# Last units of the feed-forward part moved ahead of the last output products, on one core

## What was changed

Units 3, 4 and 5 of group 0 run in the last round, after its recurrence, ahead of the turn and the normalisation of the last quarter of the mixer's output and of the four output products; they use PSUM banks 6 and 7, 4 and 5, and 6 and 7 again. VectorE's and ScalarE's parts of them move accordingly. The second load of x starts when the last bank of the recurrence is full, and not after the output products. TensorE makes unit 0 of group g+1 ahead of the down products of group g, and the other five behind them; VectorE still multiplies unit 0 only after those down products have read its target.

```diff
--- before.py
+++ after.py
@@ -37,6 +37,7 @@
 SCALE_AT = {3: 0, 5: 1, 7: 2}
 GATE_AT = {4: 0, 6: 1}
 AHEAD = {0: 0, 1: 6, 2: 0}
+LATE = {3: 6, 4: 4, 5: 6}
 PROJ_AT = {(1, 1): 1, (2, 0): 2, (2, 1): 3, (3, 0): 4, (3, 1): 5, (4, 0): 6, (4, 1): 7}
 OUT_AT = {(1, 0): 0, (1, 1): 1, (2, 1): 2, (3, 1): 3}
 Z_AT = {(4, 1): (0,), (5, 0): (1,), (5, 1): (2,)}
@@ -356,7 +357,7 @@
             n = ROUNDS - GU // SLICE
             sp.dma_start(flat(vs)[:, 0:n * SLICE].rearrange("p (s n) -> p s n", n=SLICE), slices[:, GU // SLICE:, :]
                          ).then_inc(s["ld_fd"], 16)
-            wait_read(sp, last, "end", 3)
+            wait_full(sp, last, "vn", NC * BB - 1)
             sp.dma_start(x_res[0], xv[:, 0:8, :]).then_inc(s["x_again"], 16)
             sp.dma_start(x_res[1], xv[:, 8:16, :]).then_inc(s["x_again"], 16)
             for t in range(NT):
@@ -667,6 +668,10 @@
                 if R.nxt:
                     begin(R.following(), last=R)
                 else:
+                    for f in LATE:
+                        pe.wait_ge(s["ff_h"], f - 1)
+                        for j in range(2):
+                            gate_up(f, f, 0, j, LATE[f])
                     turn_back(R, 3)
                     for t in range(4):
                         outputs(R, "end", R, t)
@@ -676,12 +681,15 @@
 
             wait_read(pe, Round(HQK - 1, 1, nxt=False), "end", 3)
             pe.wait_ge(s["ld_fd"], 16)
+            def unit(g, f):
+                n = g * FT + f
+                pe.wait_ge(s["ff_h"], n - 1)
+                for j in range(2):
+                    gate_up(n, f, g, j, (n % 2) * 2)
+
             for g in range(B):
-                for f in range(len(AHEAD) if g == 0 else 0, FT):
-                    n = g * FT + f
-                    pe.wait_ge(s["ff_h"], n - 1)
-                    for j in range(2):
-                        gate_up(n, f, g, j, (n % 2) * 2)
+                if g + 1 < B:
+                    unit(g + 1, 0)
                 pe.wait_ge(s["ff_h"], (g + 1) * FT)
                 for t in range(4):
                     n = g * 4 + t
@@ -692,6 +700,9 @@
                         m = pe.matmul(ps[4 + n % 2][:, 0:D], ffh[f][0:M, t * P:(t + 1) * P], down_w[0:M, f, :],
                                       start=(f == 0), stop=(f == FT - 1))
                     m.then_inc(s["ff_y"], 1)
+                if g + 1 < B:
+                    for f in range(1, FT):
+                        unit(g + 1, f)
 
         @block.scalar
         def _(act):
@@ -872,8 +883,10 @@
 
             begin(Round(0, 0))
             rounds(act, body)
+            for f in LATE:
+                gated_unit(f, f, LATE[f])
             for g in range(B):
-                for f in range(len(AHEAD) if g == 0 else 0, FT):
+                for f in range(FT if g else 0):
                     n = g * FT + f
                     gated_unit(n, f, (n % 2) * 2)
                 for t in range(4):
@@ -1131,7 +1144,10 @@
                     begin(R.following(), last=R)
                 else:
                     gated(R, 2)
+                    hidden(3, 3, LATE[3])
                     scale_o(R, 3)
+                    hidden(4, 4, LATE[4])
+                    hidden(5, 5, LATE[5])
                     gated(R, 3)
                     for t in range(4):
                         outputs(R, "end", R, t)
@@ -1141,9 +1157,9 @@
             rounds(dve, body)
             dve.wait_ge(s["x_again"], 32)
             for g in range(B):
-                for f in range(len(AHEAD) if g == 0 else 0, FT):
+                for f in range(FT if g else 0):
                     n = g * FT + f
-                    if f == 0 and g:
+                    if f == 0:
                         dve.wait_ge(s["ff_y"], 4 * g)
                     hidden(n, f, (n % 2) * 2)
                 for t in range(4):
```

## The computation

```python
def _L0_ffn_ref(x, lut, gate_idx, up_idx, down_idx):
    gate = einsum('bsh,oh->bso', x, lut[gate_idx])      # 256 -> 688
    up   = einsum('bsh,oh->bso', x, lut[up_idx])        # 256 -> 688
    h = silu(gate) * up
    return einsum('bsh,oh->bso', h, lut[down_idx])      # 688 -> 256

xn = layernorm(x)
s = _L0_attn_ref(xn, ...)       # projections, causal conv, recurrence over chunks, gated norm, W_out
g = silu(_L0_ffn_ref(xn, ...))
return x + s * g
```

## The kernel as it stood

| | |
|---|---|
| time, median of 3 runs | 2488.62 us (2487.84 to 2489.73) |
| profiled execution, its own time | 2487.8 us |
| its span in the profile | 2486.0 us |
| PE (TensorE) busy | 2375.4 us, 96% |
| DVE (VectorE) busy | 1625.5 us, 65% |
| ACT (ScalarE) busy | 1461.4 us, 59% |
| POOL (GpSimd) busy | 1729.1 us, 70% |
| chain that ended last, by engine | PE 87%, DVE 9%, issue 2%, ACT 2%, DMA 1% |
| mean granted TensorE clock | 0.994 of full speed |

### Its profile

How to read it: one execution, slowest core, us unless ns; L and a number is a source line. 1 busy time by engine, 2 the same in 40 slices (tenths; PEclk the granted TensorE clock), 3 DMA queues, 4 the chain that set the end, 5 groups by cost and what they waited for, 6 DMA issues and landing times.

```text
span 2486.0 us, 101436 instructions
## 1 busy us (share of the span) xinstructions
PE 2375.4 (96%) x44496; PEld 1850.3 (74%) x44496; DVE 1625.5 (65%) x2859; ACT 1461.4 (59%) x3270; POOL 1729.1 (70%) x1774
## 2 busy tenths in 40 slices
PE   3899999999999999999999999999999999999898
PEld 2687777777877777778777777778777777786544
DVE  5666676667666676677666766676667666765422
ACT  3766666665666656666666666666666666565211
POOL 2777777778877777788777777787777777887200
PEclk9999999999999999999999999999999999999999
DMA  3211110111111101111111101111111011111100
GB/s 100 54 37 35 43 29 24 35 43 30 38 38 35 43 14 39 35 43 30 33 43 35 26 26 43 35 35 37 35 43 33 20 35 43 31 38 27 50 18 17
DMA packets 71048, 90.13 MB, mean 36 GB/s; under 512 B 16720, under 2 KB 39376, under 8 KB 70480
## 3 DMA queue, kind: packets, MB, share of 16 engines
q1 hardware_dynamic: 70608, 83.63, 12.9%
HBM read 78.53 MB, written 5.08 MB: 34 GB/s over the span
## 4 chain that ended last, share of the span: by engine, by line
PE 87%; DVE 9%; issue 2%; ACT 2%; DMA 1%; SPq 0%; DVEq 0%; POOLq 0%; POOL 0%; ACTq 0%
PE ps_two L432 10%; PE ps_state L412 10%; PE ps_two L412 9%; PE ps_p L643 6%; PE ps_p L584 5%; PE ps_p L466 5%; PE ps_p L461 5%; PE ps_state L609 3%; PE ps_two L632 3%; PE ps_two L424 3%; PE ps_state L643 2%; PE ps_p L480 2%; DVE Vn L1076 2%; PE ps_state L480 2%; PE ps_p L592 2%; DVE St L1095 2%
## 5 line engine op out<-in xcount | busy, mean ns | idle before, releaser
L1196 POOL TENSOR_TENSOR Sd<-St,el 128x512 f32<-128x512 f32 x192 | 201.2, 1048 | 479.9 <-DVEq L1097 479.1
L1235 POOL TENSOR_SCALAR on<-idx_s,lutb 128x134 f32<-128x134 int32 x480 | 355.6, 744 | 27.1
L1076 DVE TENSOR_SCALAR Vn<-ps_p,bR 128x128 f32<-128x128 f32 x512 | 165.5, 349 | 247.9 <-PE ps_p L558 161.5
L960 DVE SCALAR_TENSOR_TENSOR cacc<-ps_two,cw,cacc 128x1022 f32<-128x1022 f32 (+2 forms) x192 | 245.7, 1280 | 44.1 <-ACT cacc L730 39.0
L960 DVE SCALAR_TENSOR_TENSOR cacc<-ps_state,cw,cacc 128x1022 f32<-128x1022 f32 (+2 forms) x192 | 245.7, 1279 | 39.6 <-ACT cacc L730 34.9
L412 PE MATMUL ps_state<-xnT,w_qkv 128*128 128x256 f32 x1024 | 256.1, 394 | 5.9 <-DVEq L965 5.9
L412 PE MATMUL ps_two<-xnT,w_qkv 128*128 128x256 f32 x1024 | 251.4, 389 | 0.0
L432 PE MATMUL ps_two<-xnT,w_z 128*128 128x512 f32 x512 | 250.4, 612 | 0.3 <-DVE sqk L1039 0.3
L1043 DVE STREAM_TRANSPOSE XW<-XW 128x1024 f32<-128x1024 f32 x160 | 199.3, 1245 | 36.1 <-DVE XW L1053 31.5
L845 ACT ACTIVATE Xs<-XW 64x512 f32<-64x512 f32 x320 | 201.2, 629 | 17.9 <-DVE XW L1053 10.2
L412 PEld LDWEIGHTS ps_state<-xnT,w_qkv 128*128 128x128 f32 x1024 | 185.4, 191 | 32.3 <-DVEq L965 6.3
(11 more groups left out here) (171 smaller groups left out, 6021.2 us busy)
## 6 DMA issues: line engine op xcount, KB each, us to landing
qg<-g_scratch SPq DMA_DIRECT2D x64, 512.0 KB, 7.2
g_st<-g_scratch SPq DMA_DIRECT2D x64, 256.0 KB, 5.6
w_qkv<-in_wqkvz SPq DMA_DIRECT2D x16, 512.0 KB, 3.8
w_z<-in_wqkvz SPq DMA_DIRECT2D x16, 256.0 KB, 3.2
w_o<-in_wout SPq DMA_DIRECT2D x16, 256.0 KB, 2.7
idx_s<-in_idx SPq DMA_DIRECT2D x32, 67.0 KB, 1.8
fw_scratch<-looked_up SPq DMA_DIRECT2D x32, 67.0 KB, 1.7
Kg<-in_x SPq DMA_DIRECT2D x2, 1024.0 KB, 5.7
```

The costliest lines, as they stand in the source:

```text
L960: dve.scalar_tensor_tensor(dst, both[n][:, :, 0:S - t], cw[:, kind, 3 - t:4 - t], dst, ALU.mult, ALU.add).then_inc(s["taps"], 1)
L1076: dve.tensor_scalar(Vn[:, cur, b], bank[:, 0:P], bR[:, R.par, b, c:c + 1], None, ALU.mult).then_inc(done, 1)
L1196: pool.tensor_tensor(Sd[:, :, :, :], St[:, c % 2, :, :, :], el[:, R.par, :, :, c].unsqueeze(3).broadcast_to([P, BB, RATIO, P]), ALU.mult). ...
L1235: m = pool.tensor_scalar(slots[k], idx_s[:, :], float(k), lutb[:, k:k + 1], ALU.is_equal, ALU.mult)
```

## Expected

TensorE was taken to set the time in the last 150 us. Waits of 9.2 us plus 3.1 us of clock gave 12.3 us, less 0.3 us for fills: 2476.6 us forecast, range 2474.9 to 2479.0 us.

## On the chip

The kernel needs nearly the same time, 0.44% less.

The changed kernel took 2477.69 us (median of 5 runs, 2475.72 to 2480.3) where the kernel before took 2488.62 us. The ratio is 0.9956, 95% interval 0.9942 to 0.9971: 0.44% faster, 10.9 us by the medians. Repeated beside newer runs of the kernel before it took 2477.52 us where that took 2489.97 us, 12.5 us less (ratio 0.9957, interval 0.9944 to 0.9971).

What follows compares the result with a forecast made beforehand.

Steps and rivals of the forecast that it cites:

- The first wait and its clock: Ahead of the last quarter's turn: the 2.7 us wait goes, and 1.3 us of low clock over turn and output products.
- The second wait and its clock: At unit 5, where unit 3's product waits for x: the 2.3 us wait goes, and 1.8 us of low clock.
- The clock as the cause of the slow products: Behind the 2.7 and 2.3 us waits: with both gone, 2.4 GHz throughout was expected, saving 3.1 us more.
- The waits ahead of the down products: Four waits of 1.4 us, one per group: three covered by the next group's first unit, 4.2 us; the last stays.
- The fills: Between kinds of products on TensorE: 0.3 us taken off the saving for new fills.
- The other side: Denser work lowers the clock: four units at half clock cost about 14 us more, about 2490.6 us; chance of slower 0.02.

## Afterwards

### Why the prediction was right, and where its account was off

**The main cause.** TensorE sets the time in the last 150 us, and it stood idle there or ran at half clock behind its idle time. The change put work into these waits. From the turn of the third quarter of the mixer's output to the end of the kernel (the end stretch) the time fell from 147.6 to 135.0 us, 12.6 us: 9.2 us of waits, 3.1 us of low clock behind them, and about 0.3 us of smaller things. The 135.0 us repeated to within 0.1 us in three executions, two of the changed kernel and one of it with x loaded late. The medians moved by 10.9 us in one comparison and by 12.5 us in another, and 12.0 us was forecast (2476.6 us; measured 2477.69 us).

**The first wait and its clock: right.** The prediction said that the 2.7 us that TensorE waited for the scaled last quarter would vanish behind three units of 3.4 to 3.6 us each, and with it 1.3 us of low clock. After the change there is no such wait. The turn went from 1.12 to 0.59 us and the output products from 7.81 to 7.05 us. What the low clock costs there is not the same each time: in two more executions with this wait the turn again took 1.12 us, and the output products 8.08 and 7.87 us.

**The second wait and its clock: right in size, half right in reason.** Unit 5 (the last slice of group 0's gate and up) waited 2.3 us for a product that waited for x, and then took 5.34 us where 3.58 us is normal. Both are gone. The prediction gave two reasons: no product of a unit waits for x any more, and the load runs beside the units. Either is enough, and they do not add. The early load alone, put into the kernel before, took 4.0 us from the end stretch. Taken out of the changed kernel it cost nothing: 135.0 us with it and without. There the products of the units precede VectorE's wait for x, and the first operation on an output was held back by only about 1.5 us.

**The clock as the cause of the slow products: shown.** With idle matmuls in the two waits of the kernel before, the granted clock stayed at 1.00, the turn took 0.66 us and unit 5 3.65 us, though both still waited for the same results. The end stretch became 3.1 us shorter, the sum that the prediction gave to the clock. The Trainium skill, "TensorE: Matmul & The Clock Gate", section "What's actually happening", says that the throttled rate is the default and that activity releases it. By that rule the filled waits keep the clock up, and the trace agrees (1.00 against 0.50 just behind the unfilled first wait).

**The waits ahead of the down products: the total right, the terms not separate.** The prediction said that three of the four waits of 1.4 us are covered by the next group's first unit. Three did go. But group 0's wait is covered a second time, by the move of units 3 to 5, as the output products now stand between unit 5 and the down products. With units 3 to 5 moved and the groups in their old order, three such waits were left, and the end stretch was 137.9 us, where the prediction's own terms gave 139.5. With the groups reordered and units 3 to 5 in their old place, one was left and the stretch was 143.4 us, as the terms gave. So the moved units are worth 9.7 us alone, the reordered groups 4.2 us alone, and together 12.6 us, not 13.9. The prediction lost nothing by it, since it counted the three waits once. But its terms give the moved units 8.1 us where they brought 9.7, and the reordered groups 4.2 us where they brought 2.9 on top of the moved units.

**The fills: wrong sign, small.** 0.3 us was taken off for changes between kinds of products. Such a cost is there: a unit that now follows the narrow unit 5 takes 3.63 us on the chain, where a unit that follows a full one takes 3.43. But a group of down products straight behind a unit takes 11.73 us where it takes 12.00 us behind a wait, and unit 3 went from 3.70 to 3.44 us for the same reason. Together the end stretch gained 12.6 us where waits and clock give 12.3.

**The other side did not come.** The strongest way to a slower kernel was that denser work lowers the clock. It stayed at 1.00 through 118 us with TensorE busy for 117.4 of them.

**Why the first medians show less than 12.6 us.** The kernels measured here do the same work up to the turn of the third quarter, and the profiled executions reached it at 2338.4 to 2343.5 us. The first one of the changed kernel was the latest, and a later one of the same kernel reached it at 2339.8 us. Of the 3.7 us between those two, 3.1 us arose at one place, where TensorE stood idle longer and its clock then fell (last section). Yet in all seven comparisons, with the kernel before, of the changed kernel and its variants, the median gained no more than the end stretch did, and up to 1.7 us less. Whether the change costs the part ahead something on average, up to about 2 us, is not settled by these runs.

### What to carry to other kernels

Price a wait of TensorE with the slow products behind it, and read from the granted clock whether there are any. Here a wait of 2.3 us cost 4.0 us and one of 2.7 us cost 4.0 us, while behind the four waits of 1.4 us the clock stayed at 1.00 and they cost little more than themselves. Work that is needed anyway is the best filling. When two edits cover waits, list for each wait which edit covers it: they add up only where they cover different ones. Where a run varies more in an unchanged part than the change is worth, measure from a mark in the trace that all variants share; the end stretch of the changed order repeated to 0.1 us here while whole times of the changed kernel differed by up to 5.6 us.

### What was not expected of the hardware

Executions of identical work differ by up to 5 us ahead of the mark. In the first profiled execution of the changed kernel, against that of before, more than half of it came in one step, and that step was TensorE idle time and its clock. Just ahead of this place TensorE's work lies 1.5 us later, and behind it 4.3 us later. The chain of waits there, before:

```profile
1153.20 0.25 issue
...
1153.87 1.92 PE ps_two L412 x8
1155.79 1.73 PE ps_p L643 x8
```

and in the first profiled execution after:

```profile
1154.70 1.37 issue
...
1156.48 3.61 PE ps_two L413 x8
1160.09 1.73 PE ps_p L644 x8
```

with the window of the slow products in the latter:

```profile
1156.50:1159.90 3.40, 3.40 (x8) 2.75 (x9) 2.55 (x3) 0.00 (x0) 3.40 (x5) 0.50 0.02 5
```

TensorE stood idle 1.37 us where it had stood 0.25 us, and the eight products behind took 3.61 us where they had taken 1.92, at a granted clock of 0.50: 1.1 us and 1.7 us, the step of 2.8 us. In the six other executions it stood idle 1.1 us at most at this place, and the clock stayed at 1.00. Why it stood idle longer in this one is open; "issue" means that the profile shows nothing it waited for.

It is the pattern of the end stretch once more, but behind 1.4 us of idle time. The waits ahead of the down products are as long, and they left the clock at 1.00. This window of the kernel before holds two of them whole:

```profile
2401.00:2483.00 82.00, 77.85 (x240) 42.22 (x240) 18.28 (x36) 11.89 (x25) 0.00 (x0) 1.00 0.05 18
```

So the length of a wait alone does not tell whether the clock falls behind it.

The granted clock differs in the first 100 us too: from 64.6 to 67.6 us it is 0.50 in this execution and 1.00 in that of before. How much of the other 2.3 us comes from there is not shown.
